# One accumulator in place of two for the experts' rows of a mixture-of-experts and attention kernel

## Chip, cores and metric

The kernel runs on one core of a Trainium2 chip. The metric is the device time of one execution in microseconds, as a median over several runs. One further execution was recorded by the hardware profiler.

## What is computed

```python
xn = _layernorm(x, axis=-1)                 # x: 8 x 512 x 512, so T = 4096 tokens of D = 512
s = attention(xn)                           # 16 heads of 32, output projection with bias
g = _silu(moe(xn))
x = x + s * g

# moe: a router picks 4 of 32 experts for each token; each expert has C = 160 slots
Xp = x[slots_token].reshape(E, C, d)
G = jnp.einsum('ecd,edi->eci', Xp, W_gate)
U = jnp.einsum('ecd,edi->eci', Xp, W_up)
Y = jnp.einsum('eci,eid->ecd', jax.nn.silu(G) * U, W_down)
Yf = Y.reshape(EC, d) * slots_w[:, None]
out = jnp.zeros((T, d), x.dtype).at[slots_token].add(Yf)
shared = jax.nn.silu(x @ shared_gate.T) * (x @ shared_up.T) @ shared_down.T
return (out + shared).reshape(b, s, d)
```

All of it is in float32. A token stands in up to four experts' slots, so four experts may add to one row of `out`; within one expert a token stands at most once.

## The kernel before

The kernel has three stages on one core, and each engine has one program that runs through them in order.

The **tokens' stage** goes over eight batches of 512 tokens. It normalises them, stores the normalised rows to a scratch tensor `xn_rows`, stores their transposes to `xT`, runs the router, scatters each token's number and share into a table of slots (POOL, line 275), and computes the shared expert. The shared expert's result goes from `ybuf` to the scratch tensor `acc_rows` by SP (line 230). SP also stores zeros to a second scratch tensor, `acc2_rows`, once a batch (line 220). Both tensors have the form `acc_rows[0]` and `acc_rows[1]` in the code, and the profile calls both `acc_rows`. POOL zeroes the rows of padding behind the tokens in the three scratch tensors (lines 262 to 265).

The **experts' stage** goes over 32 experts. TensorE's order for expert e is `gate_up(e + 1)`, `turn(e + 2)` (the transposes of gathered rows into `tpe`), `down(e)` into `yp`. ACT scales `yp` by the slots' shares into `ys`, in two halves of 80 rows (line 852); there are two `ys` buffers. POOL does the transfers that go by index. `gather(e)` brings an expert's 160 rows of `xn_rows` into one of three `xs` buffers, by two indirect DMAs of 80 rows (line 778), each after `turn` has read the buffer's earlier content. `scatter(e)` adds the 160 rows of `ys` to an accumulator in device memory by two indirect DMAs that accumulate (line 788): even experts add to `acc_rows[0]`, odd ones to `acc_rows[1]`. Four experts are gathered ahead, and then POOL's order is

```python
        for e in range(E):
            if e + NX + 1 < E:
                gather(e + NX + 1)
            if e == W_FROM + 2 * KT + 6:
                ahead.gpsimd(pool, 0)
            scatter(e)
```

with NX = 3. An accumulating DMA reads a row, adds to it and writes it, so two of them that may hold the same row must not be under way together. Therefore `scatter(e)` waits until the scatters of e - 2, e - 4, ... into the same accumulator have landed, and then until ACT has written `ys` (`y_done`). ACT in turn waits, before it rewrites a `ys` buffer, until the scatter that reads it has landed (line 846). SP loads the experts' weights three experts ahead, and for some of the experts also the attention's weights (`w_raw`).

The **attention stage** goes over eight batches and, in each, four groups of four heads. POOL's work there is `p_lo`, the low part of the probabilities (line 1505), which TensorE reads in `pv`. Once a batch, in the last group, SP loads the batch's rows of `acc_rows[0]` into the tile `gate` (line 1243), and POOL adds the rows of `acc_rows[1]` to it by a DMA that accumulates (lines 1517 to 1519). ACT then applies the silu (`open_gate`, line 1328), and the gate multiplies the attention's output.

Of the kernel before, what the change touches and what calls it, by code (L numbers as in the profile page):

```python
# [14 lines left out]
P = 128  # L15
D = 512
# [24 lines left out]
def tokens_stage(nc, keep, mem, ident, x, router_wT, e_bias, gateT, upT, downT,  # L41
# [94 lines left out]
    xn_stored = [sem(f"a_xn_stored{i}") for i in range(2)]  # L136
    xT_stored = [sem(f"a_xT_stored{i}") for i in range(2)]
    y_stored = sem("a_y_stored")
    zeros_stored = sem("a_zeros_stored")
    sw_loaded = [sem(f"a_sw_loaded{i}") for i in range(KT)]  # L140
    dn_loaded = [sem(f"a_dn_loaded{i}") for i in range(KT)]
    rw_loaded = sem("a_rw_loaded")
# [29 lines left out]

    x_v = x.rearrange("(b t p) d -> b p t d", p=P, t=TT)
    xn_v = xn_rows[0:T, :].rearrange("(b t p) d -> b p t d", p=P, t=TT)
    acc_v, acc2_v = (rows[0:T, :].rearrange("(b t p) d -> b p t d", p=P, t=TT) for rows in acc_rows)

    def exists(n, ahead):

# [12 lines left out]
    def sync(sp):  # L191
        sp.dma_start(xin[0][:], x_v[0]).then_inc(x_loaded[0], 16)
        sp.dma_start(rw_raw[:], router_wT.rearrange("(k p) e -> p k e", p=P)).then_inc(rw_loaded, 16)
        for k in range(KT):
            for j, w in enumerate((gateT, upT)):
                sp.dma_start(sw_raw[:, k, j * IS:(j + 1) * IS], w[k * P:(k + 1) * P, :]).then_inc(sw_loaded[k], 16)
        sp.dma_start(bias_row[:], e_bias.rearrange("(a e) -> a e", a=1).to_broadcast([P, E])
                     ).then_inc(bias_loaded, 16)
        sp.dma_start(xin[1][:], x_v[1]).then_inc(x_loaded[1], 16)
        for k in range(KT):  # L200
            sp.wait_ge(split_lo, k + 2)
            sp.dma_start(sw_raw[:, k, 0:IS], downT[k * P:(k + 1) * P, :]).then_inc(dn_loaded[k], 16)
        sp.wait_ge(ln_done, 1)
        sp.dma_start(xn_v[0], xn[0][:]).then_inc(xn_stored[0], 16)
        sp.wait_ge(xlo_done, 2)
        for part, xt in enumerate((xT_hi[0], xT_lo[0])):
            sp.dma_start(xT[0, part].rearrange("p (k s) -> p k s", k=KT), xt[:].bitcast(F32)
                         ).then_inc(xT_stored[0], 16)

        sp.wait_ge(consts_done, 10)  # L210

        def batch(n, i, u):
            c, d = u, 1 - u
            if not exists(n, 2) and exists(n, 1):
                sp.wait_ge(split_lo, 2 * KT + 1)
                next_loads(sp)
            if exists(n, 2):
                sp.wait_ge(ln_done, n + 1)
                sp.dma_start(xin[c][:], x_v[n + 2]).then_inc(x_loaded[c], 16)
            sp.dma_start(acc2_v[n], zero_rows[:].unsqueeze(1).to_broadcast([P, TT, D])).then_inc(zeros_stored, 16)  # L220
            if exists(n, 1):
                sp.wait_ge(ln_done, n + 2)
                sp.dma_start(xn_v[n + 1], xn[d][:]).then_inc(xn_stored[d], 16)
            if exists(n, 1):
                sp.wait_ge(xlo_done, 2 * n + 4)
                for part, xt in enumerate((xT_hi[d], xT_lo[d])):
                    sp.dma_start(xT[n + 1, part].rearrange("p (k s) -> p k s", k=KT), xt[:].bitcast(F32)
                                 ).then_inc(xT_stored[d], 16)
            sp.wait_ge(y_copied, TT * (n + 1))
            sp.dma_start(acc_v[n], ybuf[:]).then_inc(y_stored, 16)  # L230

        over_batches(sp, batch)

    def gpsimd(pool):
# [24 lines left out]
                  allow_small_or_imprecise_dtypes=True).then_inc(consts_done, 1)  # L259
        pool.wait_ge(consts_done, 10)  # L260
        pool.dma_start(table.rearrange("(e s) c -> e s c", e=E), empty[:]).then_inc(table_set, 16)
        for rows in (xn_rows, *acc_rows):
            pool.dma_start(rows[T:T + P, :], zero_rows[:]).then_inc(table_set, 16)
            pool.dma_start(rows[T + P:ROWS, :], zero_rows[0:CAP - P, :]).then_inc(table_set, 16)
        pool.wait_ge(table_set, 16 * 7)

        def batch(n, i, u):

# [406 lines left out]
    def sums_stored(engine):  # L675

        engine.wait_ge(y_stored, 16 * B)
        engine.wait_ge(zeros_stored, 16 * B)

    def turned_stored(engine):  # L680

# [12 lines left out]
def experts_stage(nc, keep, mem, ident, low, W_gate, W_up, W_down, xn_rows, acc_rows, table, before, load_next, split_high,  # L694
# [35 lines left out]
    gu_loaded = [sem(f"e_gu_loaded{i}") for i in range(NW)]  # L730
    dn_loaded = [sem(f"e_dn_loaded{i}") for i in range(NW)]
    gathered = [sem(f"e_gathered{i}") for i in range(NX)]
    scattered = [sem(f"e_scattered{i}") for i in range(2)]
    dn_high = sem("e_dn_high")
    dn_low = sem("e_dn_low")
    tr_done = sem("e_tr_done")
# [36 lines left out]
    def gpsimd(pool):  # L773
# [8 lines left out]

        def scatter(e):

            pool.wait_ge(scattered[e % 2], 32 * (e // 2))
            pool.wait_ge(y_done, 2 * e + 2)
            for h in range(2):
                pool.indirect_dma_start(  # L788
                    out=acc_rows[e % 2], in_=ys[e % 2][:, h, :], in_offset=None,
                    out_offset=bass.IndirectOffsetOnAxis(ap=tokens[:, h, e:e + 1].bitcast(U32), axis=0),  # L790
                    bounds_check=ROWS - 1, oob_is_err=True, compute_op=ALU.add).then_inc(scattered[e % 2], 16)

        rows_stored(pool)
        pool.dma_start(slots[:], table.rearrange("(e s) c -> e (s c)", e=E)).then_inc(slots_loaded, 16)
# [13 lines left out]
    def scalar(act):  # L808
# [28 lines left out]
        for e in range(E):  # L837
            if e + 1 < E:
                split_dn(e + 1)
                silu(e + 1)  # L840
            if e + 2 < E:
                x_copy(e + 2)
            if e + 1 < E:
                hid_high(e + 1)
            if e >= 2:
                act.wait_ge(scattered[e % 2], 32 * (e // 2))
            split_high(act, e - W_FROM - 1)
            if e == E - 2:
                ahead.scalar(act, 1)
            for h in range(2):  # L850
                act.wait_ge(down_done, 2 * e + h + 1)
                act.activation(ys[e % 2][:, h, :], yp[0:HALF, h, :], ACT.Copy, scale=shares[:, h, e:e + 1]  # L852
                               ).then_inc(y_done, 1)
            if e == E - 3:
                ahead.scalar(act, 0)
            if e == E - 2:
                ahead.scalar(act, 2)
# [92 lines left out]

    def rows_added(engine):

        for c in range(2):
            engine.wait_ge(scattered[c], 32 * (E // 2))

    def yp_read(engine):
        engine.wait_ge(y_done, 2 * E)
# [8 lines left out]
def attention_stage(nc, keep, mem, ident, low, w_hi, w_lo, xT_hi, xT_lo, qk_bias, v_bias, o_bias, xT, x, acc_rows, out,  # L966
# [62 lines left out]
    chi_done = sem("c_chi_done")  # L1029
    clo_done = sem("c_clo_done")  # L1030
    acc_loaded = sem("c_acc_loaded")
    acc_added = sem("c_acc_added")
    xin_loaded = [sem(f"c_xin_loaded{i}") for i in range(2)]
    gate_done = sem("c_gate_done")
    att_done = sem("c_att_done")
# [3 lines left out]
    last_gated = sem("c_last_gated")  # L1039

    x_v = x.rearrange("(b t p) d -> b p t d", p=P, t=TT)
    acc_v, acc2_v = (rows[0:T, :].rearrange("(b t p) d -> b p t d", p=P, t=TT) for rows in acc_rows)
    out_v = out.rearrange("(b t p) d -> b p t d", p=P, t=TT)

    last_out = [mx[:, 0, :], mx[:, 1, :], aux[0][:], aux[1][:]]
# [236 lines left out]
    def scalar(act):  # L1282
# [44 lines left out]

        def open_gate(b):

            act.wait_ge(acc_added, 16 * (b + 1))  # L1330
            act.activation(gate[:], gate[:], ACT.Silu).then_inc(gate_done, 1)
            nc.scalar.preload_act_table_set("natural_log_exp_and_others")

# [168 lines left out]
    def gpsimd(pool):  # L1502
# [9 lines left out]
        def step(b, j):  # L1512
            g = G * b + j
            for s in range(2 * GH):
                h, pair = divmod(s, 2)
                low_probs(GH * g + h, pair)
                if s == 2 and j == 3:
                    pool.wait_ge(acc_loaded, 16 * (b + 1))
                    pool.dma_start(gate[:], acc2_v[b], accum_op=ALU.add).then_inc(acc_added, 16)
                if s in (1, 3) and j in (1, 2) and has(b, 1, "x0"):  # L1520
                    use = f"x{s - 1}"
                    pool.wait_ge(aux_read[BANK[use]], turn(b, j, use) + 1)
# [139 lines left out]
def recurrent_moe_attention_kernel(nc: bass.Bass, x: bass.AP, qkv_wT: bass.AP, qkv_b: bass.AP, out_wT: bass.AP,  # L1662
# [4 lines left out]
        return nc.dram_tensor(name, shape, dt, kind="Internal").ap()  # L1667

    xn_rows = scratch("xn_rows", [ROWS, D])
    acc_rows = [scratch(name, [ROWS, D]) for name in ("acc_rows", "acc2_rows")]  # L1670
    table = scratch("slot_table", [SLOTS, 2])
    xT = scratch("xT", [B, 2, P, KT * S])

# [162 lines left out]
```

## Time and profile before

| what | value |
|---|---|
| median of 3 runs | 1524.98 us (1524.72 to 1525.54) |
| the profiled execution's own time | 1525.51 us |
| its span, first to last instruction | 1523.8 us |
| mean granted TensorE clock | 0.987 of full speed |
| TensorE busy | 1442.3 us, 95% of the span |
| POOL busy | 977.1 us, 64% |
| experts' stage, by TensorE | about 341 to 614 us of the span |

Times in the profile are microseconds from the start of the span. A wait of an engine matters for the end only if it lies on the chain of work that ended last, or comes to lie there.

### The profile page before, as it was taken

The page shows a single profiled execution, that of the slowest core. Times are in us where ns is not written, and L with a number is a line of the kernel's source. Part 1 is how long each engine was busy: PE and PEld are TensorE (multiplying, and loading weights), DVE is VectorE, ACT ScalarE, POOL GpSimd, SP SyncE. Part 2 cuts the span into 40 slices and gives each one's busy share as a digit, 9 for nine tenths or more (in the row PEclk, how much of TensorE's full clock was granted, in tenths as well). Part 3 has the DMA queues.
Part 4 walks back from the last instruction along what each step waited for, and adds up shares of the span by engine and source line. Part 5 has one row for each costly group of instructions (what it writes and reads, how often), then busy time and mean ns, then how long its engine had stood idle before and what let it go on. Part 6 is the DMA issues. An engine that isn't in the chain of part 4 may idle for free.

```text
span 1523.8 us, 23337 instructions
## 1 busy us (share of the span) xinstructions
PE 1442.3 (95%) x7524; PEld 1158.6 (76%) x7524; DVE 1028.6 (68%) x1674; ACT 936.2 (61%) x1281; POOL 977.1 (64%) x590
## 2 busy tenths in 40 slices
PE   3999999998999999899999999999999999999986
PEld 2777777777888888766777777777778778778764
DVE  6776666532343222588788788888788887887784
ACT  3433333323555444377867877878778778778775
POOL 1444444444665764477688688687787687787775
PEclk9999999998999999999999999999999999999998
DMA  8244444627999996436446356346337347256243
GB/s 285 106 164 166 166 165 165 263 74 243 341 328 319 272 280 157 81 58 165 80 115 154 67 140 148 67 119 149 73 111 169 59 122 161 49 147 136 59 149 83
DMA packets 106365, 234.60 MB, mean 154 GB/s; under 512 B 19632, under 2 KB 20656, under 8 KB 101952
## 3 DMA queue, kind: packets, MB, share of 16 engines
q1 hardware_dynamic: 87344, 203.29, 45.2%
q0 software_dynamic: 18960, 30.52, 10.1%
q8 instruction: 35, 0.57, 0.2%
q14 instruction: 26, 0.21, 0.1%
HBM read 120.98 MB, written 61.97 MB: 120 GB/s over the span
## 4 chain that ended last, share of the span: by engine, by line
PE 78%; DVE 9%; issue 5%; ACT 3%; DMA 2%; POOL 1%; SPq 0%; DVEq 0%; POOLq 0%; ACTq 0%
PE pv L1567 11%; PE gu L617 11%; PE aux L1161 9%; PE gup L906 9%; PE mx L1545 6%; PE sc L1556 6%; PE yp L921 6%; PE aux L1171 6%; PE tp L647 5%; PE aux L1580 4%; DVE neg_max L1428 3%; PE tpe L894 2%; DVE p_hi L1391 2%; ACT probs L1288 2%; PE lgT L577 1%
## 5 line engine op out<-in xcount | busy, mean ns | idle before, releaser
L1505 POOL TENSOR_TENSOR p_lo<-probs,p_hi 128x1024 fp32r<-128x1024 f32 x256 | 619.6, 2421 | 215.0 <-DVE p_hi L1391 137.1
L1288 ACT ACTIVATE probs<-sc 128x1024 f32<-128x1024 f32 x256 | 262.1, 1024 | 112.9 <-PE sc L1556 107.9
L1428 DVE TENSOR_REDUCE neg_max<-mx 128x2 f32<-128x1024 f32 x256 | 311.3, 1216 | 11.1 <-PE mx L1545 9.2
L1567 PE MATMUL pv<-p_hi,v_cols 128*96 128x512 f32 x512 | 204.0, 398 | 4.4 <-POOL p_lo L1505 4.2
L1567 PE MATMUL pv<-p_lo,v_cols 128*96 128x512 f32 x512 | 202.6, 396 | 0.0
L1391 DVE CAST p_hi<-probs 128x1024 fp32r<-128x1024 f32 x144 | 131.3, 911 | 92.0 <-ACT probs L1288 85.1
L1545 PE MATMUL mx<-k_stack,q_stack 96*128 96x512 f32 x512 | 165.7, 405 | 16.4 <-DVE neg_max L1428 15.6
L1556 PE MATMUL sc<-q_stack,k_stack 98*128 98x512 f32 x512 | 166.4, 406 | 8.1 <-ACT probs L1288 6.2
L275 POOL DMA_INDIRECT slot_table<-entry,slot_no x128 | 127.8, 999 | 43.7 <-issue 43.7
L788 POOL DMA_INDIRECT acc_rows<-ys,tokens x64 | 94.8, 1482 | 89.4 <-ACT ys L852 65.1
L906 PEld LDWEIGHTS gup<-xt,raw_gu 128*128 128x128 f32 x1024 | 144.5, 198 | 5.6 <-issue 2.2
L906 PE MATMUL gup<-xt,raw_gu 128*128 128x160 f32 x1024 | 146.3, 301 | 1.8 <-ACT xt L817 1.8
L1545 PEld LDWEIGHTS mx<-k_stack,q_stack 96*128 96x128 f32 x512 | 93.3, 190 | 57.1 <-DVE neg_max L1428 29.1
L1294 ACT ACTIVATE p_hi<-probs 128x1024 fp32r<-128x1024 f32 x112 | 118.8, 1060 | 4.6 <-PE pv L1567 1.1
L1567 PEld LDWEIGHTS pv<-p_hi,v_cols 128*96 128x96 f32 x512 | 82.9, 162 | 39.2 <-POOL p_lo L1505 10.0
L1567 PEld LDWEIGHTS pv<-p_lo,v_cols 128*96 128x96 f32 x512 | 83.6, 163 | 35.7
L1556 PEld LDWEIGHTS sc<-q_stack,k_stack 98*128 98x128 f32 x512 | 85.9, 191 | 26.1 <-ACT probs L1288 9.4
L617 PE MATMUL gu<-xT_hi,sw_hi 128*128 128x512 f32 x256 | 103.6, 405 | 0.0
L617 PE MATMUL gu<-xT_lo,sw_hi 128*128 128x512 f32 x256 | 102.1, 399 | 0.0
L617 PE MATMUL gu<-xT_hi,sw_lo 128*128 128x512 f32 x256 | 102.1, 399 | 0.0
L1161 PE MATMUL aux<-xT_hi,w_hi 128*128 128x512 f32 x256 | 101.3, 396 | 0.4 <-DMA xT_lo<-xT 0.4
L1161 PE MATMUL aux<-xT_lo,w_hi 128*128 128x512 f32 x256 | 101.6, 397 | 0.0
(196 smaller groups left out, 3072.7 us busy)
## 6 DMA issues: line engine op xcount, KB each, us to landing
raw_gu<-in_W_gate_dram SPq DMA_DIRECT2D x32, 512.0 KB, 5.3
raw_gu<-in_W_up_dram SPq DMA_DIRECT2D x32, 512.0 KB, 8.2
raw_dn<-in_W_down_dram SPq DMA_DIRECT2D x32, 512.0 KB, 9.0
q_stack<-q_hi SPq DMA_DIRECT2D x128, 128.0 KB, 3.2
k_stack<-k_hi SPq DMA_DIRECT2D x128, 128.0 KB, 3.2
xT_hi<-xT SPq DMA_DIRECT2D x9, 1024.0 KB, 4.9
xT_lo<-xT SPq DMA_DIRECT2D x9, 1024.0 KB, 8.8
xin<-in_x_dram SPq DMA_DIRECT2D x8, 1024.0 KB, 8.3
```

The costliest lines, as they stand in the source:

```text
L275: pool.indirect_dma_start(out=table, out_offset=bass.IndirectOffsetOnAxis(ap=slot_no[:, j:j + 1], axis=0), in_=entry[:, t, k, :], in_offse ...
L617: last = pe.matmul(gu[mt % 2][:, j, :], w[:, k, at:at + P], xt[:, k, :], start=(k == 0 and q == 0), stop=(k == KT - 1 and q == 2))
L906: last = pe.matmul(gup[e % 2][:, it, j * CAP:(j + 1) * CAP], raw_gu[e % NW][:, j, k, at], xt[e % 2][:, k, :], start=(k == 0), stop=(k == K ...
L1161: last = pe.matmul(aux[bank][:], w[:, k, cols], xt[:, k, :], start=(k == 0 and q == 0), stop=(k == KT - 1 and q == 2))
L1288: act.activation(probs[pair][:], sc[:], ACT.Exp, scale=SCALE).then_inc(exp_done, 1)
L1294: act.activation(p_hi[pair][:], probs[pair][:], ACT.Copy).then_inc(phi_done[pair], 1)
L1391: dve.tensor_copy(p_hi[pair][:], probs[pair][:]).then_inc(phi_done[pair], 1)
L1428: dve.tensor_reduce(neg_max[h // 2][:, h % 2, 2 * tp:2 * tp + 2], mx[:], AX.X, ALU.max, negate=True).then_inc(mx_read, 1)
L1505: pool.tensor_tensor(p_lo[pair][:], probs[pair][:], p_hi[pair][:].bitcast(F32), ALU.subtract).then_inc(plo_done, 1)
L1545: last = pe.matmul(mx[:, n, :], stack[0][g2][0:K3, h, at], stack[1][g2][0:K3, h, :], start=True, stop=True)
L1556: last = pe.matmul(sc[:, n, :], stack[1][g2][:, h, at], stack[0][g2][:, h, :], start=True, stop=True)
L1567: last = pe.matmul(pv[h % 2][0:VW, :], v_cols[c // 2][:, 2 * pair + n, (c % 2) * 2 + h // 2, first:first + 3, :] .rearrange("p b d -> p (b ...
```

## The change

The second accumulator goes. All experts add to one `acc_rows`, which the tokens' stage has filled with the shared expert's result. With it go the eight stores of zeros on SP, two of POOL's stores to the rows of padding, and the eight adding DMAs of the attention stage; ACT's silu waits for SP's load instead. `scatter(e)` now waits until both DMAs of every earlier expert have landed, e - 1 among them. The order of POOL's loop is as quoted above: the gathers of expert e + 4 stand in front of the scatters of expert e. ACT's wait ahead of `ys` is for the same scatters as before, those up to e - 2.

```diff
-    acc_v, acc2_v = (rows[0:T, :].rearrange("(b t p) d -> b p t d", p=P, t=TT) for rows in acc_rows)
+    acc_v = acc_rows[0:T, :].rearrange("(b t p) d -> b p t d", p=P, t=TT)
...
-            sp.dma_start(acc2_v[n], zero_rows[:].unsqueeze(1).to_broadcast([P, TT, D])).then_inc(zeros_stored, 16)
...
-        for rows in (xn_rows, *acc_rows):
+        for rows in (xn_rows, acc_rows):
             pool.dma_start(rows[T:T + P, :], zero_rows[:]).then_inc(table_set, 16)
             pool.dma_start(rows[T + P:ROWS, :], zero_rows[0:CAP - P, :]).then_inc(table_set, 16)
-        pool.wait_ge(table_set, 16 * 7)
+        pool.wait_ge(table_set, 16 * 5)
...
         engine.wait_ge(y_stored, 16 * B)
-        engine.wait_ge(zeros_stored, 16 * B)
...
-    scattered = [sem(f"e_scattered{i}") for i in range(2)]
+    scattered = sem("e_scattered")
...
         def scatter(e):
 
-            pool.wait_ge(scattered[e % 2], 32 * (e // 2))
+            if e > 0:
+                pool.wait_ge(scattered, 32 * e)
             pool.wait_ge(y_done, 2 * e + 2)
             for h in range(2):
                 pool.indirect_dma_start(
-                    out=acc_rows[e % 2], in_=ys[e % 2][:, h, :], in_offset=None,
+                    out=acc_rows, in_=ys[e % 2][:, h, :], in_offset=None,
                     out_offset=bass.IndirectOffsetOnAxis(ap=tokens[:, h, e:e + 1].bitcast(U32), axis=0),
-                    bounds_check=ROWS - 1, oob_is_err=True, compute_op=ALU.add).then_inc(scattered[e % 2], 16)
+                    bounds_check=ROWS - 1, oob_is_err=True, compute_op=ALU.add).then_inc(scattered, 16)
...
             if e >= 2:
-                act.wait_ge(scattered[e % 2], 32 * (e // 2))
+                act.wait_ge(scattered, 32 * (e - 1))
...
-        for c in range(2):
-            engine.wait_ge(scattered[c], 32 * (E // 2))
+        engine.wait_ge(scattered, 32 * E)
...
-            act.wait_ge(acc_added, 16 * (b + 1))
+            act.wait_ge(acc_loaded, 16 * (b + 1))
...
-                if s == 2 and j == 3:
-                    pool.wait_ge(acc_loaded, 16 * (b + 1))
-                    pool.dma_start(gate[:], acc2_v[b], accum_op=ALU.add).then_inc(acc_added, 16)
...
-    acc_rows = [scratch(name, [ROWS, D]) for name in ("acc_rows", "acc2_rows")]
+    acc_rows = scratch("acc_rows", [ROWS, D])
```

## Rows read from the trace of the kernel before

**Rows 1.** The page: TensorE's busy time, share, instructions; the chain's shares.

```profile
PE 1442.3 (95%) x7524; PEld 1158.6 (76%) x7524; DVE 1028.6 (68%) x1674; ACT 936.2 (61%) x1281; POOL 977.1 (64%) x590
...
PE 78%; DVE 9%; issue 5%; ACT 3%; DMA 2%; POOL 1%; SPq 0%; DVEq 0%; POOLq 0%; ACTq 0%
```

**Rows 2.** The chain in order of time, experts' stage: start us, us, what.

```profile
348.45 6.45 PE gup L906 x32
...
445.09 4.35 PE gup L906 x32
...
453.10 4.35 PE gup L906 x32
```

**Rows 3.** POOL's timeline, experts' stage: start us, us, what [idle before, releaser].

```profile
454.73 1.45 POOL L788 DMA_INDIRECT acc_rows<-ys,tokens  x1 [2.24 <-ACT ys L852]
456.48 1.42 POOL L788 DMA_INDIRECT acc_rows<-ys,tokens  x1 [0.30 <-issue]
...
459.53 1.00 POOL L778 DMA_INDIRECT xs<-xn_rows,tokens  x1 [0.30 <-issue]
```

**Rows 4.** Timeline of all engines, 452 to 470 us.

```profile
452.29 0.67 ACT L852 ACTIVATE ys<-yp,shares 80x512 f32<-80x512 f32 x1
...
453.14 0.69 ACT L852 ACTIVATE ys<-yp,shares 80x512 f32<-80x512 f32 x1 [0.18 <-PE yp L921]
...
457.28 1.07 PE L894 MATMUL tpe<-ident,xs 80*128 80x80 f32 x8
...
458.15 0.43 PE L921 MATMUL yp<-dn_hi,he_hi 128*80 128x512 f32 x1
```

**Rows 5.** Line 788, one scatter each: first of 26, last of 26, last of all.

```profile
L788 POOL DMA_INDIRECT acc_rows<-ys,tokens x1: 1400/1400/1400, 368.4 to 368.4; - x1
DMA to landing us min/median/max: 5.6/5.6/5.6
...
L788 POOL DMA_INDIRECT acc_rows<-ys,tokens x1: 1415/1415/1415, 568.7 to 568.7; - x1
DMA to landing us min/median/max: 6.2/6.2/6.2
...
L788 POOL DMA_INDIRECT acc_rows<-ys,tokens x1: 1399/1399/1399, 617.5 to 617.5; - x1
DMA to landing us min/median/max: 3.9/3.9/3.9
```

**Rows 6.** Two stretches: engines' busy us, then PEclk, DMA share, GB/s.

```profile
380.00:452.00 72.00, 72.00 (x469) 63.60 (x468) 27.64 (x33) 39.59 (x61) 45.72 (x37) 1.00 1.05 341
524.00:572.00 48.00, 48.00 (x313) 42.38 (x312) 13.34 (x19) 22.82 (x36) 31.32 (x25) 1.00 0.98 280
```

**Rows 7.** DMA issues, 366 to 577 us: count, median us to landing.

```profile
xs<-xn_rows,tokens POOLq DMA_INDIRECT x52, 7.0
```

**Rows 8.** The page, DMA issues: count, KB each, median us to landing.

```profile
acc_rows<-zero_rows SPq DMA_DIRECT2D x8, 1024.0 KB, 10.2
...
gate<-acc_rows POOLq DMA_DIRECT2D x8, 1024.0 KB, 9.0
```

**Rows 9.** Timeline, attention stage, around one adding DMA.

```profile
942.25 1.27 POOL L1519 DMA_DIRECT2D gate<-acc_rows  x1
942.25 1.06 ACT L1294 ACTIVATE p_hi<-probs 128x1024 fp32r<-128x1024 f32 x1
```

**Rows 10.** TensorE alone in one stretch: us, busy us, PEclk, DMA share, GB/s.

```profile
830.00:844.00 14.00, 14.00 (x66) 1.00 0.76 146
```

**Rows 11.** Instructions on the tile `gate`: ns min/median/max, first and last start.

```profile
L1519 POOL DMA_DIRECT2D gate<-acc_rows x8: 1262/1274/1400, 722.6 to 1490.4; - x8
L1331 ACT ACTIVATE gate<-gate x8: 1909/1918/1919, 757.2 to 1511.5; 128x2048 f32<-128x2048 f32 x8
```

**Rows 12.** TensorE alone in two stretches, columns as in rows 10.

```profile
346.00:350.00 4.00, 2.86 (x14) 0.50 0.48 141
...
619.00:625.00 6.00, 3.14 (x18) 1.00 0.20 29
```

More of the change, by code:

```diff
@@ L138, in tokens_stage @@
     y_stored = sem("a_y_stored")
-    zeros_stored = sem("a_zeros_stored")
     sw_loaded = [sem(f"a_sw_loaded{i}") for i in range(KT)]
@@ L1031, in attention_stage @@
     acc_loaded = sem("c_acc_loaded")
-    acc_added = sem("c_acc_added")
     xin_loaded = [sem(f"c_xin_loaded{i}") for i in range(2)]
@@ L1041, in attention_stage @@
     x_v = x.rearrange("(b t p) d -> b p t d", p=P, t=TT)
-    acc_v, acc2_v = (rows[0:T, :].rearrange("(b t p) d -> b p t d", p=P, t=TT) for rows in acc_rows)
+    acc_v = acc_rows[0:T, :].rearrange("(b t p) d -> b p t d", p=P, t=TT)
     out_v = out.rearrange("(b t p) d -> b p t d", p=P, t=TT)
```

## Prediction

> **What bounds the kernel now.** I read the table of engines and the shares of the chain that ended last first: TensorE is busy for 95% of the span and holds 78% of the chain, DMA 2% and POOL 1% of it [rows 1]. So nothing that is only taken off the DMA queues or off POOL shortens the end by itself. Then I read the chain in order of time through the experts' stage. Once the stage runs evenly it holds TensorE alone, one expert's `gate_up`, the next one's transposes and `down`, and `gate_up` recurs after 453.10 - 445.09 = 8.01 us [rows 2]. Against this pace everything below is held.
>
> POOL in the same stretch issues, for each expert, two scatters and then two gathers [rows 3]. The reader is to see two distances. The second scatter starts 456.48 - 454.73 = 1.75 us after the first. And the first starts 0.90 us after the result that releases it: ACT's second `ys` copy ends at 453.14 + 0.69 = 453.83 [rows 4]. The wait for the scatters of two experts back never shows; POOL waits for ACT.
>
> Last I asked each scatter's own time from issue to landing. The second scatters of experts 0 to 25 take, in order, 5.6, 6.3, 6.9; 6.9, 7.1, 7.0, 7.9, 7.2, 8.1, 9.3, 7.4, 8.6, 7.5, 7.2; 6.9, 5.8, 7.9, 6.4, 8.8, 7.6, 8.2, 6.0, 5.7, 5.6, 7.6, 6.2 us. That is 185.7 us for 26, and the very last one, on a queue that is otherwise idle, takes 3.9 (the rows are the first and the last of the 26, then that one, [rows 5]). The DMA engines are full meanwhile: their share is 1.05 at 341 GB/s where `w_raw` is loaded too, and 0.98 at 280 GB/s later [rows 6].
>
> **The change part by part.** *The new wait.* `scatter(e)` waits until both scatters of e - 1 have landed, not those of e - 2. One expert then takes POOL 0.90 (release to first scatter) + 1.75 (to the second) + its landing. The 0.90 is seen behind an ACT release; I take it for a release by a DMA too, with 0.3, POOL's gap between two issues back to back (456.48 less 454.73 + 1.45, [rows 3]), as the lower end. With 0.90 the pace is 2.65 + landing: 8.25 us with the shortest landing of the 26, 11.95 with the longest, each above 8.01. So the wait turns from never to always, and the scatters fall behind TensorE by 26 x (2.65 - 8.01) + 185.7 = 46.3 us by expert 26, if landings stay.
>
> *What stands behind the wait.* POOL's queue is in order, so the two gathers that follow scatter n, for expert n + 5, go late with it. In rows: they are issued at 458.20 and 459.53 behind scatter 11, the second lands 7.0 us later (the median of 52 [rows 7]) at 466.5, and TensorE transposes those rows three experts on, at 457.28 + 2 x 8.01 = 473.30 [rows 3, 4]. That is 6.8 us of cover. The other thing behind it is ACT, which rewrites `ys` of n at 452.29 + 2 x 8.01 = 468.31, while scatter 11 lands at 456.48 + 8.6 = 465.1: 3.2 us, and TensorE needs ACT's `yp` copies only 458.15 - 453.83 = 4.3 us after their end, in all 7.5 us [rows 4]. The gathers run out first. From a lag of 6.8 us on, TensorE waits in `turn` and the stage goes at the scatters' pace.
>
> *How far landings shorten.* Once TensorE is held, weights are asked for more slowly too. Unchanged landings cost 46.3 - 6.8 = 39.5 us, the upper end; landings as on the idle queue, 3.9 us, give a pace of 6.55 us and cost nothing, the lower end. Between them I go by the two stretches of this trace. Experts 3 to 13 average 84.2 / 11 = 7.65 us at 341 GB/s, experts 14 to 25 average 82.7 / 12 = 6.89 us at 280. A pace of 9.5 us would ask the first stretch for 341 x 8.01 / 9.5 = 288 GB/s, about what the second has now, so I give it 6.89: pace 9.54. The second would fall to about 253 GB/s at a pace of 8.85; that is some four tenths of the step from 341 to 280, which would make 6.5 us, and the lower six of its twelve landings average 35.7 / 6 = 5.95; I take 6.2, between the two: pace 8.85. The sum: experts 0 to 2, still unslowed, 3 x 2.65 + 18.8 - 3 x 8.01 = 2.7 us; 11 x (9.54 - 8.01) = 16.8; 12 x (8.85 - 8.01) = 10.1; together 29.6, less the cover of 6.8: **22.8 us lost**.
>
> The Trainium skill (page "DMA: Bandwidth & Descriptors", section "Anatomy of one DMA — SWDGE (gpsimd) path") puts a DMA issued by GpSimd at about 2.0 us fixed plus its bytes over 436 GB/s; my estimate from it for 80 rows of 2 KB is 2.4 us, a pace of 5.05 us, and no loss at all. The trace bears it out nowhere: 3.9 us on the idle queue, 5.6 to 9.3 under load [rows 5]. So it stays a rival.
>
> *Zeroing.* Eight stores of 1 MB leave SP's queue in the tokens' stage, and two of POOL's small stores at its start go [rows 8]. The chain there is TensorE's and DVE's arithmetic (all its DMA waits in the whole span are 2% [rows 1], and the one of the tokens' stage is the first load of `x`, issued ahead of every zero store). Were a zero store in somebody's way, it would have to show there. So I take 0 for the gain; a loss is excluded, since SP's queue only gets shorter. POOL's wait for the zeros goes as well; its other half, for `ybuf`'s stores, ends later.
>
> *The adding DMA.* Eight issues of 1.27 us leave POOL's queue in the attention stage, with 9.0 us to landing each [rows 8]. At 942.25 one stands in front of a `p_lo`, but the `p_hi` which that `p_lo` reads ends only at 942.25 + 1.06 = 943.31, so POOL would have waited as long [rows 9], and TensorE is busy for all of 830 to 844 us around another one [rows 10]. ACT's gate is far behind: 757.2 against an issue at 722.6, and in the last batch 1511.5 against 1490.4 + 9.0 [rows 8, 11]. In that batch the chain passes through POOL's `p_lo`, so there one issue could count: 0 to 1.27 us. I take 0, as in the batches that the rows show; without the cover of `p_hi` it would be 1.27 us a batch.
>
> *The end of the stage.* From expert 27 on no gathers stand behind the scatters, and with landings near 3.9 us [rows 5] one expert takes POOL about 6.55 us, so the lag shrinks. POOL's last two memsets, behind the last scatter, may come a few us later, but TensorE asks for them only ahead of the first scores. Nothing there.
>
> The sum: 0 + 0 + 22.8 us on the profiled execution's 1525.51 us (its span is 1523.8) is 1548.3; the median of the runs shown is 0.53 lower, so **1547.8 us**.
>
> **The rivals.** *Landings give way* (hidden after all): the time stays at 1525 if landings drop under 8.01 - 2.65 = 5.36 us as soon as TensorE is held, or POOL wakes in 0.3 us and they drop under 5.96. For it: the undisturbed experts near the end are at 5.6 to 6.2. Against it: nothing has thinned the traffic before TensorE is late, and then only in proportion. Chance 0.15, the Trainium skill's figure above included. *The other side: POOL's adding DMA was paid in the attention stage.* If each of its eight issues held `p_lo` and with it TensorE, 8 x 1.27 = 10.2 us come back, and with landings under 5.36 us the time is 1514.8. It decides from about 3 us up. The full TensorE of [rows 10] speaks against it. Chance 0.05. *Dearer than the upper end:* held once an expert, TensorE loses its clock. After the long wait ahead of the first expert it is granted 0.50, the lower of its two levels, and that `gate_up` of 32 matmuls takes 6.45 us instead of 4.35 [rows 2, 12]; 23 experts x 2.1 us on top would give about 1595. But where it is busy for 3.14 of 6 us, at 619 to 625, it is granted 1.00 [rows 12], and here it would be idle for about 1 us in 9. Chance 0.05.
>
> **How the numbers follow.** The serial chain sets the pace, with a loss between about 4 and 40 us: 0.75. I count within 0.2% (3 us, about what a measurement of this kernel can tell from no change) as the same. Slower: 0.73 of the 0.75 and the 0.05, so 0.78; same 0.17; faster 0.05. The range of 0.8 goes from 1526, inside the hidden case, to 1566, the median with unchanged landings and a little over.
>
> **What would show it.** Right: `gate_up` to `gate_up` near 9 us between 400 and 590 us; POOL idle before each scatter by some 3 us, released by the scatter before and not by ACT; TensorE idle in front of `tpe`, put down to `xs`'s gathers; scatters landing in 6 to 7 us; the tokens' and the attention stage as long as now. Wrong: a pace of 8.01 still, or TensorE held by ACT (`ys`) and not by gathers, or a shorter attention batch.

## Result and profile after

After: **1561.47 us** (median of 4 runs, 1540.33 to 1562.36), before 1524.95 (4 runs): ratio 1.0213 [1.0138, 1.0289], 36.5 us slower where 22.8 were forecast. The runs of after do not agree with each other as those of before do. The profiled one is the fastest. The record has one more run of the same kernel beside these four, 1562.31, and six more stand below as the experiment `again`: of the eleven, two lie near 1541 and nine between 1554.5 and 1563.9. The two groups are not two states of the clock: a run of 1561.47 us shows the same mean granted clock as the one of 1540.33, 0.984. So two profiles of after are read here: the first (1540.33, span 1538.5) and the one of `again` (1563.37, span 1561.6), which is like most runs.

The pages, engine shares and shares of the chain, first of after, then of the second profile:

```profile
PE 1448.7 (94%) x7524; PEld 1162.9 (76%) x7524; DVE 1024.6 (67%) x1674; ACT 935.2 (61%) x1281; POOL 972.2 (63%) x580
...
PE 72%; DVE 10%; issue 6%; DMA 6%; ACT 3%; POOL 1%; SPq 0%; DVEq 0%; POOLq 0%; ACTq 0%
```

```profile
PE 1454.1 (93%) x7524; PEld 1163.5 (75%) x7524; DVE 1023.4 (66%) x1674; ACT 932.0 (60%) x1281; POOL 976.5 (63%) x580
...
PE 62%; DMA 14%; issue 9%; DVE 9%; ACT 4%; POOL 2%; POOLq 0%; DVEq 0%; SPq 0%; ACTq 0%
```

Against [rows 1] TensorE's busy time has grown by less than the executions (1442.3 to 1448.7 and 1454.1 us); what has grown most is the share of DMA in the chain, from 2% to 6% and to 14%. The chain in order of time says where (start us, us, what). After:

```profile
378.40 8.29 DMA acc_rows<-ys,tokens
389.27 7.61 DMA acc_rows<-ys,tokens
...
427.70 8.45 DMA acc_rows<-ys,tokens
438.74 6.88 DMA acc_rows<-ys,tokens
451.27 8.01 DMA xs<-xn_rows,tokens
...
511.35 4.35 PE gup L904 x32
...
519.37 4.35 PE gup L904 x32
```

The second profile:

```profile
414.73 7.15 DMA acc_rows<-ys,tokens
424.47 7.05 DMA acc_rows<-ys,tokens
434.11 7.32 DMA acc_rows<-ys,tokens
...
580.31 7.32 DMA acc_rows<-ys,tokens
590.22 6.43 DMA acc_rows<-ys,tokens
```

The reader is to see two regimes. Up to 451 us both chains go from scatter to scatter, one behind the landing of the one before, 9 to 11 us apart. Then the faster execution returns to TensorE with `gate_up` 519.37 - 511.35 = 8.02 us apart, as in [rows 2]. The other keeps the scatters' pace to the end of the stage.

One expert of POOL in the second profile (timeline: start us, us, what, [idle before, releaser]), to be held against [rows 3]:

```profile
518.80 1.45 POOL L786 DMA_INDIRECT acc_rows<-ys,tokens  x1 [2.47 <-DMA acc_rows<-ys,tokens]
520.55 2.19 POOL L786 DMA_INDIRECT acc_rows<-ys,tokens  x1 [0.31 <-issue]
...
524.37 1.01 POOL L775 DMA_INDIRECT xs<-xn_rows,tokens  x1 [0.30 <-issue]
527.72 1.45 POOL L786 DMA_INDIRECT acc_rows<-ys,tokens  x1 [2.34 <-DMA acc_rows<-ys,tokens]
```

The scatter at 518.80 was released by a landing and not by ACT. The second one starts 520.55 - 518.80 = 1.75 us later and takes 6.3 us to land, and 527.72 - (520.55 + 6.3) = 0.87 us after that the next expert's starts.

What was waited for between 360 and 640 us in the second profile (us in total, times, longest):

```profile
ACT ys L850 <- DMA acc_rows<-ys,tokens: 84.4, 18, 7.1
POOL acc_rows L786 <- DMA acc_rows<-ys,tokens: 81.2, 25, 5.2
...
PE tpe L892 <- DMA xs<-xn_rows,tokens: 21.4, 18, 2.9
```

The first and the last gate of the attention stage (line, count, ns min/median/max, first and last start), for after and for the second profile:

```profile
L1327 ACT ACTIVATE gate<-gate x8: 1910/1917/1919, 768.5 to 1522.4; 128x2048 f32<-128x2048 f32 x8
```

```profile
L1327 ACT ACTIVATE gate<-gate x8: 1909/1917/1919, 791.4 to 1545.3; 128x2048 f32<-128x2048 f32 x8
```

Against 757.2 and 1511.5 [rows 11] the first gate is 11.3 and 34.2 us late, the last 10.9 and 33.8: all of that delay was there by the first gate, and the 23 us between the two profiles with it. But the executions are 1540.33 - 1525.51 = 14.8 and 37.9 us longer. The missing 3.9 and 4.1 us lie behind the last gate. SyncE's wait at the end of the block, and POOL's drain there, one of the last instructions of its program (ns min/median/max, first and last start), in after:

```profile
SPq L1670 <- PEq L1670: 4.1, 1, 4.1
```

```profile
L1670 POOLq DRAIN  x1: 7344/7344/7344, 1530.9 to 1530.9; - x1
```

and in the kernel before:

```profile
L1677 POOLq DRAIN  x1: 3506/3506/3506, 1520.1 to 1520.1; - x1
```

The drain takes 7344 - 3506 = 3.8 us more. That is a second cost of the change, and the prediction had no line for it.

### The profile page after: what moved, and what is told of

Its sections match the earlier page's. It is cut to its first block, busy times and chain, and to the rows that moved or that the text cites. A ratio compares the mean times of both kernels' runs of the same rounds, so it can differ in the third digit from the quotient of the medians.

```text
span 1538.5 us, 23294 instructions
## 1 busy us (share of the span) xinstructions
PE 1448.7 (94%) x7524; PEld 1162.9 (76%) x7524; DVE 1024.6 (67%) x1674; ACT 935.2 (61%) x1281; POOL 972.2 (63%) x580
## 4 chain that ended last, share of the span: by engine, by line
PE 72%; DVE 10%; issue 6%; DMA 6%; ACT 3%; POOL 1%; SPq 0%; DVEq 0%; POOLq 0%; ACTq 0%
PE pv L1560 11%; PE gu L615 10%; PE aux L1157 9%; PE mx L1538 6%; PE sc L1549 6%; PE gup L904 6%; PE aux L1167 6%; PE tp L645 5%; PE yp L919 4%; PE aux L1573 4%; DMA acc_rows<-ys,tokens 4%; DVE neg_max L1424 3%; DVE p_hi L1387 2%; ACT probs L1284 2%; PE tpe L892 1%
## 5 line engine op out<-in xcount | busy, mean ns | idle before, releaser
L1538 PE MATMUL mx<-k_stack,q_stack 96*128 96x512 f32 x512 | 166.0, 405 | 15.1 <-DVE neg_max L1424 14.3
```

The lines of the kernel that those rows point to most:

```text
L1538: last = pe.matmul(mx[:, n, :], stack[0][g2][0:K3, h, at], stack[1][g2][0:K3, h, :], start=True, stop=True)
```

## Experiments

Theory S is the prediction's: the new wait makes a serial chain out of release, two issues and a landing. Rival R puts the cost into what was removed.

**The wait alone** (`wait_only`): two accumulators, zeros and adding DMA stay.

```
-            pool.wait_ge(scattered[e % 2], 32 * (e // 2))
+            if e > 0:
+                pool.wait_ge(scattered[(e - 1) % 2], 32 * ((e + 1) // 2))
```

> The kernel before with one edit: scatter(e) waits for the landing of e - 1 (in the other accumulator) instead of e - 2. Zeroing, the adding DMA and both accumulators stay. Theory S: the whole loss is in this wait, so +15 to +37 us against the kernel before, as the changed kernel. Rival R (the two accumulators and their removal matter, for instance two read-modify-writes to one tensor get dearer): within 3 us of the kernel before.

Measured: 1555.81 us (6 runs, 1536.51 to 1560.93), ratio 1.0217 [1.0202, 1.0232]; the median is 30 us above before's 1525.86. The wait alone makes the loss of after but for the last 4 us (its drain takes 3506 ns), and its spread too, with two of the six runs near 1537. R, which wanted it within 3 us of before, is out.

**The removals alone** (`removals_only`).

```
-            sp.dma_start(acc2_v[n], zero_rows[:].unsqueeze(1).to_broadcast([P, TT, D])).then_inc(zeros_stored, 16)
...
-                if s == 2 and j == 3:
-                    pool.wait_ge(acc_loaded, 16 * (b + 1))
-                    pool.dma_start(gate[:], acc2_v[b], accum_op=ALU.add).then_inc(acc_added, 16)
```

> The kernel before with the other part of the change: no store of zeros in the batches and no adding DMA; two accumulators and the old wait stay. It leaves the odd experts' rows out of the sum. Theory S and my prediction: 0, with at most 1.3 us gained in the last batch. Rival G (the adding DMA was paid in every batch): 10 us shorter.

Measured: 1530.69 us (1528.47 to 1531.49), ratio 1.0031 [1.0019, 1.0043]: 4.8 us *slower* than before. Its gates:

```profile
L1329 ACT ACTIVATE gate<-gate x8: 1909/1917/1919, 756.4 to 1510.2; 128x2048 f32<-128x2048 f32 x8
```

The last gate comes 1511.5 - 1510.2 = 1.3 us earlier, 0.8 of which is there at the first one; both are less than runs of one kernel differ by. Behind it POOL's drain takes 7344 ns here as well. No execution of this kernel comes near the 10 us that the rival of a paid adding DMA wanted back.

**A late DMA** (`late_dma`): the removals alone, and one 64-byte store that POOL issues at 1503.66.

```
         over_groups(pool, step)
+        pool.dma_start(late_rows, ident[0:1, 0:16]).then_inc(late_stored, 16)
+        pool.wait_ge(late_stored, 16)
```

> The kernel before without its zero stores and adding DMA (the run without them took 1530.69 us, POOL's drain at the end of the block 7344 ns against 3506 ns in the kernel before), plus one store of 64 bytes that POOL issues behind the last batch's last p_lo and waits for. Theory D (the last stretch of a POOL that has issued no DMA since the experts' stage costs a dearer drain): the drain is near 3.5 us again, SyncE's wait for TensorE's end of block near 0.2 us, and the time 3 to 4 us shorter than without the store, 1526 to 1528 us. Rival (the drain is dearer for another reason, such as the number of DMAs of the whole run or the missing semaphore): drain 7.3 us, time 1530 to 1532 us, the store's own 1 to 2 us on top at most.

Measured: 1525.61 us (11 runs), ratio 0.9998 [0.9989, 1.0007], so 5 us came back, a little more than forecast. The drain and SyncE's last wait:

```profile
L1676 POOLq DRAIN  x1: 2936/2936/2936, 1518.4 to 1518.4; - x1
```

```profile
SPq L1676 <- DMA out_dram<-gate: 1.6, 1, 1.6
```

Theory D is borne out: with a DMA of POOL shortly before, its drain takes 2.9 us, and SyncE's last wait is for the store of the output, as in the kernel before (1.6 us there too). In after, POOL's last DMA stands at 630 us, 900 us ahead of its drain; in the kernel before, the adding DMA stood near the end and so kept that cost away. Why a drain is dearer behind a long stretch without a DMA, no run shows.

**After once more** (`again`), for a second profile and more runs.

> The changed kernel once more, nothing edited. Its first executions fell into two groups, one at 1540.3 us (the one with the trace) and the others at 1561.5. Theory S (one expert's scatters must land before the next one's start, and that chain sets the pace): both groups come again, and a trace of the longer one would show POOL's pace above 8.01 us to the end of the stage, where the trace of 1540.3 shows 8.0 from expert 13 on. Rival E (the longer executions lose time outside the experts' stage, as the first trace lost 4 us at the very end in a wait for TensorE's queue): the stage lasts as in the first trace and something else is 20 us longer.

Measured: 1559.19 us (6 runs, 1541.36 to 1563.86), ratio 1.0193 [1.0155, 1.0231]. Its rows stand above; rival E is out, as the two profiles differ by 23 us already at the first gate. Two more of its rows, and the same of after, are stretches of 50 and 48 us (engines' busy us, then granted clock, DMA share, GB/s). The second profile:

```profile
460.00:510.00 50.00, 44.83 (x275) 38.21 (x274) 13.02 (x17) 21.21 (x34) 27.50 (x21) 0.97 0.81 234
524.00:572.00 48.00, 42.08 (x250) 35.47 (x249) 10.08 (x14) 17.97 (x30) 29.06 (x22) 0.93 0.77 217
```

After, and its scatters from 460 to 572 us:

```profile
524.00:572.00 48.00, 48.00 (x314) 42.38 (x313) 13.23 (x18) 22.78 (x37) 33.63 (x26) 1.00 0.95 278
```

```profile
DMA to landing us min/median/max: 4.6/5.6/6.4
```

The same scatters in the second profile:

```profile
DMA to landing us min/median/max: 3.9/6.4/9.2
```

That is the wrong way round for the prediction's feedback: at 217 GB/s landings are longer than at 278. Taken one by one, the second scatters of experts 0 to 25 sum to 181.8 us in the second profile, against 185.7 before. Over experts 3 to 13 they did shorten, from 7.65 to 7.05 us on average; over experts 14 to 25 they grew, from 6.89 to 7.10.

**Weights thinned** (`thin_weights`): a quarter of each expert's gate and up weights is loaded from the fourth expert on.

```
+        part = KT if e < NW else 1
+        sp.dma_start(raw_gu[e % NW][:, 0, 0:part], gate_v[e][:, 0:part]).then_inc(gu_loaded[e % NW], 16)
```

> The changed kernel with less traffic: from the fourth expert on, only a quarter of each gate and up weight is loaded (the rest keeps an earlier expert's values), so 0.75 MB an expert less. Theory S with landings set by the weights' traffic: the second scatters land in about 4.5 us, POOL's pace by itself would be 7.1 us, TensorE is held no longer and the time is back at 1525, at most 1530. If landings are set by the scatters themselves (read, add, write), they stay at 5.5 to 7 us and the time stays above 1535.

Measured: 1529.07 us (10 runs, 1527.75 to 1530.7), ratio 1.0021 [1.0012, 1.003]. One stretch and the scatters from 460 to 572 us:

```profile
524.00:572.00 48.00, 48.00 (x313) 42.45 (x312) 13.23 (x18) 22.80 (x37) 31.56 (x25) 1.00 0.69 183
```

```profile
DMA to landing us min/median/max: 4.4/5.4/6.5
```

With landings of 5.4 us TensorE is busy throughout this stretch, and what is left of the loss, 1529.07 - 1525.86 = 3.2 us, is about the drain. So the chain costs nothing once landings are near the 8.01 - 2.65 = 5.36 us that the prediction gave as its limit, and it is the weights' transfers that lengthen landings. Whether by their rate or by the size of each burst this run does not tell, as both fell.

**More cover** (`cover_xs`, `cover_both`). A fourth buffer for gathered rows; then a third one for `ys` as well. In the second kernel the last three experts must use two `ys` buffers again, since the third one's place belongs to the attention stage by then; room for it comes from one of the eight `w_raw` buffers, so the last load of attention weights waits for the first buffer to be read.

```
-    NX = 3
+    NX = 4
...
-    ys = [sb(f"ys{i}", [HALF, 2, D]) for i in range(2)]
+    ys = [sb(f"ys{i}", [HALF, 2, D]) for i in range(2)] + [ahead_ys]
...
-            if e >= 2:
-                act.wait_ge(scattered, 32 * (e - 1))
+            if e >= 3:
+                act.wait_ge(scattered, 32 * (e - 2 if e < 29 else e - 1))
```

> After with four buffers for gathered rows in place of three, and gathers one expert further ahead. If the gathers are what runs out first (the prediction's step), their cover grows by 8.0 us and that of ys, 0.7 us longer, decides: 0.7 us gained at most, and TensorE is held by ACT's ys alone. If ys runs out first already, as ACT's 18.3 us of waits for scatters in after against 5.6 us of TensorE's for gathers suggest: nothing gained, TensorE's waits for gathers gone. Both: 1541 to 1564 us, median near 1558; the trace's waits tell them apart.

> After with four buffers for gathered rows and three for ys: both covers 8.0 us longer, the serial chain of scatters as before. Theory S (the chain's pace sets the loss, and covers only say from which lag on): 8 us off after's 1559.2, about 1551 us, less where an execution locks in to 8.0 us early (down to 1532 us). Rival (TensorE is held by something else that the new wait brings, such as the traffic itself): as after, 1559 us.

Measured: `cover_xs` 1559.7 us (4 runs), ratio 1.0214 [1.0199, 1.0229]; `cover_both` 1562.41 us (6 runs, 1540.66 to 1565.02), ratio 1.016 [1.0109, 1.021]. No gain is seen from either, where theory S had 8 us for the second; that forecast missed. TensorE's waits from 360 to 640 us in `cover_xs` are all of one kind:

```profile
PE yp L919 <- ACT ys L850: 20.2, 14, 3.0
```

where the second profile of after had 21.4 us of `tpe` behind gathers. So the gathers did run out first, as the prediction said, and `ys` takes their place at once, as its 7.5 us against 6.8 said too. In `cover_both` TensorE is held less in the same stretch (16.5 us in all), and what looks like the rest is waited for at the end. ACT in that kernel, at the last experts:

```profile
625.11 1.26 ACT L850 ACTIVATE ys<-yp,shares 80x512 f32<-80x512 f32 x2 [8.38 <-DMA acc_rows<-ys,tokens]
...
641.72 1.26 ACT L850 ACTIVATE ys<-yp,shares 80x512 f32<-80x512 f32 x2 [7.29 <-DMA acc_rows<-ys,tokens]
```

That these waits are why nothing was gained is argued, not shown: three buffers to the very end were not tried.

**Where in the burst** (`late_weights`, `behind_scatter`, `behind_late`, `behind_half`). The good execution of after had its second scatters some 4 us behind the start of an expert's loads (1.5 MB asked for within about 1 us, a burst; its place is counted from the first load), those of the second profile mostly at 0 to 3.4 us from expert 9 to 24. Theory P: this place, not the mean rate (rival M), sets the landing. Four kernels move the burst:

```
late_weights:    if e > NW:
                     sp.wait_ge(down_done, 2 * (e - NW))
behind_scatter:  if e >= NW + 2:
                     sp.wait_ge(scattered, 32 * (e - NW - 1))
behind_half:     if e >= NW + 2:
                     sp.wait_ge(scattered[0], 16 * (e - NW - 1))
```

> After, with the weights of an expert asked for 3.66 us later: behind down of the expert four back as well as behind gate_up of the expert three back. The bytes and their mean rate stay. Theory P (a scatter lands by where in a burst of weights it is issued): the scatters, so far issued 7.0 us behind a burst's start, now come 3.3 us behind it, which is where the scatters of the best execution of after stood with landings of 4.6 to 6.4 us; pace near 8.0 from the start, TensorE held for 0 to 8 us, 1528 to 1538 us, and less spread than 1541 to 1564. Rival M (landings go by the mean rate): same landings, 5.6 to 9.3 us, and a time as after's, 1550 to 1562 us. If the weights come too late, TensorE waits for raw_gu and the trace says so.

> After, with the weights of expert e asked for only when the scatters of e - 5 have landed (the scatter that so far was issued 1.0 us ahead of that burst). Bytes and mean rate stay. Theory P (a scatter lands late when it shares the queues with a burst of weights, whatever the mean rate): a scatter now finds only the end of the burst before it, 3.5 to 5 us behind its start, as in the one execution of after that came back to 8.0 us; landings of 4.5 to 6 us from the first expert on, pace 8.0, TensorE held for 0 to 6 us, 1529 to 1536 us with the 3.9 us of POOL's drain in it, and a spread of a few us in place of 24. Rival M (landings go by the mean rate of traffic): 6.5 to 7.5 us at 8.0 us per expert, the chain at 9 to 10 us, 1550 to 1562 us. If the later burst leaves TensorE without weights, the trace shows gate_up waiting for raw_gu.

> The same, plus the store of 64 bytes that POOL issues behind the last p_lo and waits for. Theory D: 3.5 to 5 us shorter than without it. With theory P as well 1525 to 1531 us: level with the kernel before, at best 1 us under it (the 1.3 us that the trace without zeroing and adding DMA showed at the last gate). Rival M: 1546 to 1558 us.

> As the run in which weights waited for both scatters of e - 5, but they wait for the first of the two alone, which lands some 1.7 us before the second (each half counts on a semaphore of its own for it). With both, the burst started with the landing that also releases the next scatter, and all scatters stood 2.52 us behind a burst's start with landings of 7.0 us. Theory P: now they stand 4.2 us behind it, where after's best execution stood with 4.6 to 6.4 us; landings near 5.5, pace 8.0 to 8.5, 1530 to 1545 us. Rival M (mean rate, or a burst as such wherever it stands): landings of 6.5 to 7 us, pace 9 to 9.5, 1555 to 1570 us.

Measured (5 runs each): `late_weights` 1549.34 us (1543.18 to 1553.58), 1.014 [1.0118, 1.0162]; `behind_scatter` 1570.72 (1566.86 to 1572.33), 1.0288 [1.0273, 1.0303]; `behind_late` 1561.83, 1.0242 [1.0228, 1.0257]; `behind_half` 1552.51 (1548.86 to 1553.04), 1.0165 [1.0151, 1.0179]. P's forecasts were too low in all four, by 7.5 us (`behind_half`, above the end of its range) to 35 us (`behind_scatter`). M's ranges missed all four as well, by 0.7 to 8.7 us and on both sides: `behind_scatter` lies above, `behind_half` below. What came as P has it is that the place counts: the same bytes, asked for about 1 us earlier against the scatters, are worth 1570.72 - 1552.51 = 18 us. Landings make most of that: the second scatters of experts 0 to 25 sum to 182.3 us in `behind_scatter` and 166.0 in `behind_half`. TensorE's own waits for late weights (`raw_gu`), 5.7 and 0.2 us, are no part of that chain: POOL is released by landings in `behind_scatter` as often as in the second profile, 25 times from 360 to 640 us. The burst's first load and the second scatter behind it, `behind_scatter`:

```profile
526.96 0.33 SPq L752 DMA_DIRECT2D raw_gu<-in_W_gate_dram  x1
...
529.48 2.19 POOL L788 DMA_INDIRECT acc_rows<-ys,tokens  x1 [0.30 <-PE tpe L894]
```

```profile
DMA to landing us min/median/max: 7.0/7.0/7.0
```

and `behind_half`:

```profile
514.47 0.33 SPq L752 DMA_DIRECT2D raw_gu<-in_W_gate_dram  x1
...
518.03 2.19 POOL L789 DMA_INDIRECT acc_rows<-ys,tokens  x1 [0.30 <-issue]
```

```profile
DMA to landing us min/median/max: 5.5/5.5/5.5
```

In the first kernel the burst starts with the landing that releases the next scatter, so the second scatter stands 2.52 us behind it in nearly every expert, and lands in 6.4 us on average from expert 12 to 27; in the other it stands mostly at 3.4 us and lands in 6.1. Place and landing together make 9.0 and 9.7 us on average. Over experts 3 to 10, where `w_raw` is loaded too, landings average 8.3 and 7.3 us, and both sums are near 10.8. P's forecast for `behind_scatter` failed in the place: a held chain issues a scatter 0.8 us after a landing, so a burst tied to that landing meets it each time. `behind_late` adds the late store of `late_dma` and is 8.9 us shorter: its profile's last gate comes 5.2 us earlier than that of `behind_scatter` (1547.5 against 1552.7), which is within what the experts' stage differs between executions, and the rest lies behind it, with a drain of 2934 ns against 7344.

`late_weights` did not hold its place: its second scatters wander from 1.5 to 13.7 us behind a burst's start, and where they stand at 3.2 to 3.9 us, from expert 20 to 24, they land in 5.6 us on average. All profiles with such bursts and the new wait, nine of them, say the same when their second scatters of experts 14 to 25 are sorted by place:

| second scatter, from the first load of the burst | scatters | mean landing |
|---|---|---|
| 0.1 to 0.5 us ahead of it | 5 | 8.3 us |
| 0 to 2 us behind | 5 | 7.6 us |
| 2 to 3 us behind | 35 | 6.7 us |
| 3 to 4 us behind | 38 | 6.2 us |
| 4 to 5 us behind | 19 | 5.3 us |
| 5 to 6 us behind | 5 | 4.9 us |

(One more stands 12.3 us behind and lands in 4.3 us.) This is the strongest sign in the record that the place sets the landing, with 5.36 us reached only from about 4 us behind the burst. The chain can reach any place; in the three profiles with the old wait 29 of 36 such scatters stand 1.0 us ahead of a burst and land in 6.5 us on average. The single landings in a row of the table lie up to 3 us apart, so the place is not the whole of it.

**The burst in three parts** (`spread_late`): gate, up and down meant to be asked for some 3 us apart, with the late store.

```
+        if e > NW:
+            sp.wait_ge(down_done, 2 * (e - NW))
         sp.dma_start(raw_gu[e % NW][:, 1], up_v[e])...
...
-            sp.wait_ge(dn_low, e - NW + 1)
+            sp.wait_ge(dn_low, e - NW + 2)
```

> After, with an expert's three loads of 0.5 MB asked for apart: gate's as now, up's 3.66 us later (behind down of the expert four back), down's 6.5 us later (behind one more dn_lo); and with the late store of 64 bytes of POOL, which is worth about 4 us by itself. Where weights waited for landings, the second scatter landed 9.1 to 9.3 us behind a burst's start whether it was issued 2.5 or 3.4 us behind it, so it seems to land when the bytes asked for ahead of it are through. Theory Q (that queue of bytes, not the rate): with a third of the burst ahead of it a scatter lands in 4.5 to 6 us wherever it stands, pace 8.0, TensorE held for 0 to 8 us, 1524 to 1534 us. Rival M (the mean rate, unchanged): 6.5 to 7 us, pace 9 to 9.5, 1548 to 1558 us.

Measured: 1558.6 us (6 runs, 1549.67 to 1563.05), ratio 1.02 [1.017, 1.0229]. One stretch:

```profile
524.00:572.00 48.00, 39.93 (x241) 33.57 (x241) 10.66 (x15) 18.07 (x30) 29.79 (x21) 0.96 0.80 211
```

At 211 GB/s, the lowest rate of all kernels with full weights, the second scatters of experts 14 to 25 land in 7.55 us on average, the longest of all. But the loads did not come apart as meant. One second scatter and the loads behind it:

```profile
547.71 2.19 POOL L788 DMA_INDIRECT acc_rows<-ys,tokens  x1 [0.30 <-issue]
548.63 0.33 SPq L758 DMA_DIRECT2D raw_dn<-in_W_down_dram  x1
549.00 0.44 SPq L750 DMA_DIRECT2D raw_gu<-in_W_gate_dram  x1
551.90 0.33 SPq L753 DMA_DIRECT2D raw_gu<-in_W_up_dram  x1
```

From expert 14 to 25 down's load and the next gate's stand together each time, 0.7 to 0.9 and 1.1 to 1.3 us behind the start of the second scatter, while POOL still works on it. So each scatter meets two thirds of a burst close behind its start, where landings were long in the table too. That they are the longest of all is not explained by it. Theory Q's forecast missed, but the scatter that it speaks of, alone behind a third of the burst, did not occur there, so Q is not refuted. Rival M nearly has the time (1548 to 1558), but with 6.5 to 7 us and not 7.55, and its longest landings come at the lowest rate. The Trainium skill (page "DMA: Bandwidth & Descriptors", section "SWDGE vs HWDGE vs iDMA") says that GpSimd's and SyncE's transfers go through different queues of a DMA engine, which takes them in turn; taken alone, that would have a scatter share with a burst rather than wait for all of it. In the table a scatter that stands about 2 us later lands about 1.4 us sooner, which is neither the whole 2 us of a wait for the burst's end nor nothing; no run here settles it.

## Why the prediction came out as it did

*The wait is the loss, and through the chain:* right. `wait_only` has all of it but the end. The chain's terms were right too: 0.87 us from landing to next scatter above, about 0.83 over the stage (0.90 taken), and 1.75 to the second issue.

*What stands behind it:* right. Gathers first, `ys` next to nothing later (`cover_xs`).

*How far landings shorten:* this is the step that failed, above all in the term of experts 14 to 25, and it is most of the missing time. The prediction made landings of 6.89 and 6.2 us out of falling traffic, by rates of two stretches. In the second profile they average 7.05 over experts 3 to 13, nearly as forecast, but 7.10 over 14 to 25, and the scatters' pace is 9.64 and 9.72 us instead of 9.54 and 8.85. In the prediction's own sum: 11 x (9.64 - 8.01) = 17.9 (16.8 foreseen), 12 x (9.72 - 8.01) = 20.5 (10.1), experts 0 to 2 3 x (9.06 - 8.01) = 3.2 (2.7); together 41.6, of which 33.8 us reach the last gate, which leaves 7.8 for the cover (6.8). The term of experts 14 to 25 alone has 10.4 of the 11.0 us between 33.8 and the 22.8 forecast; the other 4.1 us of this execution's 37.9 are the end's. So the loss lies nearer to the prediction's upper end, unchanged landings with 39.5 us, than to its middle, and the range held because that end was in it. Two stretches of one trace had been read as cause and effect, though they differ in more than rate: the faster one loads `w_raw`. `thin_weights` shows that less weight traffic shortens landings, `again` and `spread_late` that a lower rate by itself does not when TensorE is held, and the table by place what moves them instead: once the chain holds the stage, scatters leave the place 1.0 us ahead of a burst at which most of them stood before, and fall anywhere against it. That this is the cause is made likely by the table, not shown.

*The hidden rival* (landings give way) takes over in some executions: in the profiled one landings settle at 5.45 us over experts 14 to 25 and the pace at 8.09, within 0.1 us of the 5.36 that it named. What decides which way an execution goes is where scatters and bursts fall against each other, so much `behind_scatter`, `behind_half` and the table by place make likely: the second scatters of experts 14 to 25 stand 3.4 to 4.5 us behind a burst's first load in the first profile, and in the second mostly at 1.3 to 3.7. How the queues turn that into a landing stays open.

*Zeroing and the adding DMA at nothing:* right for what they do where they stood, with at most 1.3 us gained at the last gate. The 0.4 us by which the stretch from first to last gate is shorter in after lies within the 0 to 1.27 us named for the last batch. *The end:* missed. The sum had no term for POOL's drain, which the last adding DMA had kept short; 3.9 us.

*The clock* rival: the granted clock falls to 0.97 and 0.93 in two stretches above, far from 0.50, the lower level. TensorE after its 2.91 us wait for gathers in the second profile, and at full clock again:

```profile
539.05 1.28 PE L892 MATMUL tpe<-ident,xs 80*128 80x80 f32 x8 [2.91 <-DMA xs<-xn_rows,tokens]
540.05 0.69 PE L919 MATMUL yp<-dn_hi,he_hi 128*80 128x512 f32 x1
540.55 0.63 PE L919 MATMUL yp<-dn_hi,he_lo 128*80 128x512 f32 x1
...
543.83 0.39 PE L919 MATMUL yp<-dn_hi,he_lo 128*80 128x512 f32 x1
```

Seven `yp` matmuls take about 0.63 us instead of 0.39, some 1.7 us, behind one of the longest waits. TensorE's busy time in this profile is 1454.1 - 1442.3 = 11.8 us longer than before. As it still waits 21.4 us for gathers besides, the scatters and not its own pace hold the stage; without the slower matmuls it would, by this reading, have waited that much longer.

*What was to be seen:* `gate_up` recurs at (592.3 - 396.65) / 21 = 9.3 us in the second profile (near 9 was named), POOL is idle 2 to 3 us before a scatter, released by the scatter before, TensorE waits for `xs`. Landings are a little above the 6 to 7 us named. The tokens' and attention stages keep their length up to the last gate.

No kernel here beats the one before. The nearest, the removals with a late store, is level with it (0.9998), and since it leaves out the second accumulator's rows, it only bounds what dropping that accumulator could give.

## What to carry to other kernels

Where a step is made to wait for its predecessor's landing, write the chain (release, issues, landing) and hold it against the stage's pace; if it is above, take landings as they are and do not grant them relief from traffic that the stall itself will thin, unless a run shows it. Buffers ahead of such a chain put the stall off, and here nothing was gained by them. Where a short transfer on such a chain meets bursts of loads, look at how far behind a burst it is issued, before the mean rate. Before a DMA is dropped, look at what the engine that issued it does next, to the very end of the program.

## What the runs showed of the hardware

POOL's drain at the end of the block took 7.3 to 7.6 us in each profile of a kernel whose POOL had issued no DMA for some 900 us, 3506 ns where one stood 30 us ahead of it, and 2934 to 2936 ns where one stood 15 us ahead. The last scatter of 80 rows that adds took 3.8 to 4.0 us to land in every profile, where hardly anything else moves; over all scatters it was 3.6 to 9.5 us. Beside bursts of an expert's weights the second scatter landed in 8.3 us on average where it stood 0.1 to 0.5 us ahead of a burst, and in 4.9 where it stood 5 to 6 us behind its first load (five scatters each). A kernel whose stage runs on such a chain had executions 22 us apart on one chip, where the kernel before varied by 1 to 4 us. The Trainium skill's fit (page "DMA: Bandwidth & Descriptors", section "Anatomy of one DMA — SWDGE (gpsimd) path"), which gave an estimate of 2.4 us, agrees with none of these landings.
